# One list more in a graph kernel: the last body consumes a list too, and four pack buffers instead of three, loaded at the end of ScalarE's list steps

## The chip, the cores and the metric

The kernel runs on one core of a Trainium2 chip. The metric is the device time of one execution in microseconds (us). A profiled execution gives the trace, in which the span is the time from the first to the last instruction.

## The reference

A graph layer over 12500 nodes of 128 features and 412500 edges, sorted by target (`dst`), followed by a residual sum and a layer norm:

```python
x_i = x[src] * edge_weight[:, None]
x_j = x[dst]
h = relu(concatenate([x_i, x_j], axis=1) @ W1 + b1)
messages = h @ W2 + b2
out = zeros_like(x).at[dst].add(messages)
return layernorm(x + out)
```

## The kernel before, in words

**Tables.** W1 is split in two, so that the work of an edge becomes a sum of two rows: A = x @ W1[0:128] and B = x @ W1[128:256] + b1. Both tables are made once, in the first part of the execution, and kept in DRAM. B, and later a second copy of A (`A3_tab`), are held as three bf16 parts that add up to the f32 value. An edge is then relu(w * A[src] + B[dst]), and W2 is applied after the sum over edges of one target window.

**Standard blocks.** Most edges go through blocks of 1024 edges. For each block GpSimd (POOL) issues eight indirect DMAs (`gather`, L847), 128 rows of A each, into a ring of eight blocks; a gather of block s may only start when block s-8 has been used. SyncE (SP) loads the window of B and the positions of the targets. TensorE (PE) spreads B over the edges (`spread_window`, L1670), VectorE (DVE) computes w * A + B (`pre_hidden`, L1201, eight instructions), ScalarE (ACT) applies the relu (`hidden`, L979), PE sums over the edges (`sum_edges`, L1680), ACT copies the sum (`copy_sums`, L969 and L972), PE applies W2 (`messages`, L1688 and L1689), and DVE adds into `sumT` (`add_sums`, L1211).

**Lists.** The rest of the edges go through lists of 3840 edges whose A rows are not gathered by POOL. A list covers a stretch of targets; its edges are sorted into slots by source pair of chunks (the counting half: `ranks_before`, `find_places`, `place_loads`, `turn_slots`), and a body later the list is consumed in 13 packs. A pack is eight chunks of `A3_tab`, 768 KB, loaded from the queue of ScalarE (`load_pack`, L1023; the last pack has two loads, L1027 and L1029) into a ring of three buffers `a_pack`. PE selects rows with one-hot matrices (`gather_b`, L1755; `gather_a`, L1742), DVE adds (`add_slots`, L1404), ACT applies the relu (`hidden_slots`, L1016) and PE sums by target (`scatter_slots`, L1766). After the last pack a list is finished: `sum_list` (L1420, L1424), a diagonal by ACT (L1066), `finish_list` (L1775, L1776), `add_list` (L1433).

**Bodies.** The order of the work is written out by hand. 291 standard blocks are divided over 32 bodies, of nine blocks each and ten in bodies 0, 30 and 31. Body 0 counts list 0 and, between its blocks, makes `A3_tab` in 25 pieces ("quads"; piece numbers `i * QUADS // SIZES[0]`, all done by the end of the body). Bodies 1 to 29 count one list and consume another, body 30 only consumes, body 31 has standard blocks alone and finishes the last list: 30 lists. Within a consuming body, steps -2 to 13 of a list are laid over the blocks by `steps_in`: step j does the hidden and copies of one pack, and starts others. All engines run their instructions in program order, and a DMA that ACT issues stands in this order like any other instruction. In the last block of a body ACT does, in this order: `copy_sums` of the block before, `hidden`, then

```python
if 0 < k < LISTS and i == SIZES[k] - 1:
    for q in range(3):
        load_pack(k, 1, r, q)
for j in todo[:1]:
    step_list(k, 0, 1 - r, j)
...
    spread_one_hots(s + 2, (s + 2) % RING)
...
for j in todo[1:]:
    step_list(k, 0, 1 - r, j)
```

and then, in the next body, `copy_sums` of this last block, `hidden` of the new first block, and the first step of the next list. The burst of three loads fills the three buffers for the next list; the other ten packs are loaded one in each step.

## Time and profile before

| what | us |
|---|---|
| time, median of 3 runs (3162.07 to 3164.37) | 3162.6 |
| time of the profiled execution | 3162.14 |
| its span | 3160.4 |
| PE busy | 2636.9 |
| VectorE busy | 2457.9 |
| ScalarE busy | 1906.8 |
| GpSimd busy | 2241.8 |

The mean granted clock of TensorE in the span is 0.886 of full speed (2.4 GHz). Busy times are unions over the span; issuing a DMA is not counted as busy, except for the indirect ones of GpSimd. The profiled execution lies 0.5 us under the median of the runs.

### The profile page before, as it was taken

Reading aid. Unit: us, or ns where it says so; the run is one execution under the profiler, and the core shown is the slowest. Engines: PE = TensorE matmul, PEld = TensorE weight load, DVE = VectorE, ACT = ScalarE, POOL = GpSimd, SP = SyncE. Lnnn points to the kernel's source line nnn. Section 1 sums busy time; section 2 is a strip of 40 time slices with the busy share of each in tenths; the row PEclk is TensorE's granted clock in tenths of the full one; section 3 lists DMA queues with packets and bytes.
Section 4 is the critical chain, followed back from the end, with each engine's and each line's share of the span. In section 5 each row is a group of like instructions: output and inputs, shape, how many; then the busy total and the mean of one; then the engine's idle time right before and its main releaser. Section 6 shows DMA issues by size and latency. Waiting matters only on the chain.

```text
span 3160.4 us, 92952 instructions
## 1 busy us (share of the span) xinstructions
PE 2636.9 (83%) x32179; PEld 2439.5 (77%) x32179; DVE 2457.9 (78%) x7176; ACT 1906.8 (60%) x4077; POOL 2241.8 (71%) x2376
## 2 busy tenths in 40 slices
PE   6645789988999999888988899988888898888763
PEld 5434788888888888888888888888888788888752
DVE  3755788887888888888887888887878788886526
ACT  4434566666666666666666666666666566666527
POOL 2746677777777777777777777777777777777760
PEclk9755899999999999999999999999999999999755
DMA  8756888888888888888888878888878778888525
GB/s 244 251 157 177 234 232 237 232 224 221 238 230 232 230 234 245 243 226 241 226 224 226 226 219 227 242 236 223 224 220 234 213 215 243 231 224 231 136 57 162
DMA packets 892715, 692.62 MB, mean 219 GB/s; under 512 B 201024, under 2 KB 851646, under 8 KB 892151
## 3 DMA queue, kind: packets, MB, share of 16 engines
q10 hardware_dynamic: 392103, 299.89, 31.5%
q1 hardware_dynamic: 425680, 234.33, 28.8%
q0 software_dynamic: 74496, 152.72, 17.8%
q8 instruction: 258, 4.23, 0.6%
q14 instruction: 178, 1.46, 0.2%
HBM read 646.25 MB, written 40.35 MB: 217 GB/s over the span
## 4 chain that ended last, share of the span: by engine, by line
POOL 29%; DVE 27%; issue 16%; PE 15%; DMA 4%; ACT 3%; ACTq 2%; SPq 2%; DVEq 1%; POOLq 0%
POOL rows L847 29%; DVE arrays L1201 6%; DVE arrays L1404 5%; DVE spare L1356 4%; PE bank L1742 3%; PE bank L1680 3%; DVE arrays L1394 3%; PE bank L1766 2%; ACTq L1023 2%; DVE arrays L1190 2%; DVE arrays L1386 2%; PE bank L1755 2%; PE bank L1670 1%; DVE spare L1344 1%; DMA spare<-A_tab 1%
## 5 line engine op out<-in xcount | busy, mean ns | idle before, releaser
L847 POOL DMA_INDIRECT rows<-A_tab,src_now x2328 | 2223.9, 955 | 775.8 <-issue 700.9
L1201 DVE SCALAR_TENSOR_TENSOR arrays<-rows,meta_now,bank 128x128 f32<-128x128 f32 x2328 | 624.0, 338 | 158.9 <-issue 152.3
L1680 PE MATMUL bank<-arrays 128*128 128x64 f32 x4656 | 637.6, 296 | 24.1 <-DVE sumT L1211 12.3
L1680 PEld LDWEIGHTS bank<-arrays 128*128 128x128 f32 x4656 | 609.8, 211 | 33.6 <-issue 25.7
L979 ACT ACTIVATE arrays<-arrays 128x1024 f32<-128x1024 f32 x291 | 307.1, 1055 | 517.8 <-DVE arrays L1201 508.5
L1404 DVE SCALAR_TENSOR_TENSOR arrays<-bank,spare,arrays 128x128 f32<-128x128 f32 x1500 | 420.6, 340 | 239.0 <-PE bank L1742 218.4
L1742 PE MATMUL bank<-spare,arrays 128*128 128x128 bf16 x9000 | 588.5, 224 | 8.8 <-DVE arrays L1404 6.4
L1742 PEld LDWEIGHTS bank<-spare,arrays 128*128 128x128 bf16 x9000 | 554.0, 100 | 15.9 <-issue 11.1
L1766 PE MATMUL bank<-arrays 128*128 128x128 f32 x3000 | 444.3, 294 | 73.3 <-ACT arrays L1016 73.3
L1670 PE MATMUL bank<-b_part,spread 64*128 64x128 bf16 x6984 | 273.6, 230 | 214.5 <-DVE arrays L1201 177.3
L1766 PEld LDWEIGHTS bank<-arrays 128*128 128x128 f32 x3000 | 386.5, 201 | 82.9 <-issue 79.6
L1670 PEld LDWEIGHTS bank<-b_part,spread 64*128 64x128 bf16 x6984 | 225.5, 101 | 266.6 <-issue 228.6
L1010 ACT COPY arrays<-bank 128x512 f32<-128x512 f32 (+1 forms) x390 | 221.3, 568 | 273.1 <-PE bank L1755 245.8
L1755 PE MATMUL bank<-arrays 128*128 128x128 bf16 x4500 | 338.5, 228 | 7.9 <-ACT arrays L1002 7.1
L1016 ACT ACTIVATE arrays<-arrays 128x512 f32<-128x512 f32 (+1 forms) x390 | 233.8, 599 | 146.9 <-issue 125.2
L1755 PEld LDWEIGHTS bank<-arrays 128*128 128x128 bf16 x4500 | 288.2, 104 | 33.2 <-ACT arrays L1002 9.4
L997 ACT ACTIVATE arrays<-arrays,lane 128x512 bf16<-128x512 bf16 (+1 forms) x390 | 275.5, 707 | 9.5 <-DMA arrays<-slot_tab 9.5
L1356 DVE TENSOR_TENSOR spare<-spare,bank 128x1250 bf16<-128x1250 bf16 x180 | 260.3, 1446 | 0.0
L1386 DVE TENSOR_SCALAR arrays<-arrays,lane 128x512 bf16<-128x512 bf16 x780 | 249.2, 360 | 13.1 <-DMA arrays<-slot_tab 13.0
L1394 DVE TENSOR_TENSOR arrays<-bank,spare 128x512 f32<-128x512 f32 (+1 forms) x390 | 256.0, 656 | 0.0
L1002 ACT ACTIVATE arrays<-arrays 128x512 bf16<-128x512 bf16 (+1 forms) x390 | 239.3, 614 | 12.4
L957 ACT ACTIVATE apart<-at_row,spread_no 128x512 bf16<-128x512 bf16 x291 | 205.4, 706 | 32.9 <-DMA b_part<-B_tab 32.9
(156 smaller groups left out, 2842.6 us busy)
## 6 DMA issues: line engine op xcount, KB each, us to landing
spare<-A_tab ACTq DMA_DIRECT2D x360, 768.0 KB
arrays<-slot_tab SPq DMA_DIRECT2D x360, 256.0 KB
rows<-A_tab,src_now POOLq DMA_INDIRECT x2328
at_row<-at_tab SPq DMA_DIRECT2D x582, 64.0 KB
b_part<-B_tab SPq DMA_DIRECT2D x582, 48.0 KB
spare<-A_tab ACTq DMA_DIRECT2D x60, 192.0 KB
B_tab<-arrays SPq DMA_DIRECT2D x24, 384.0 KB, 2.8
A_tab<-spare SPq DMA_DIRECT2D x24, 384.0 KB, 2.8
```

The costliest lines, as they stand in the source:

```text
L847: nc.gpsimd.indirect_dma_start(out=rows[:, slot, t, :], out_offset=None, in_=A_tab, in_offset=bass.IndirectOffsetOnAxis(ap=src_now[:, slot ...
L979: nc.scalar.activation(here, here, ACT.Relu).then_inc(hid_ready, 1)
L1201: last = nc.vector.scalar_tensor_tensor(out=hid[:, slot % 2, t, :], in0=rows[:, slot, t, :], scalar=meta_now[:, slot % RING, 1, t:t + 1], ...
L1356: nc.vector.tensor_tensor(load[:, i % 2, 0:n, :, :], digits[:, i * SLICE:i * SLICE + n, :].unsqueeze(3).broadcast_to((P, n, KINDS, WORDS)) ...
L1386: last = nc.vector.tensor_scalar(a_spread[:, at_ring(r, q, 2), c, 0:n], slot_row[:, slot, 0, 0:n], lane[:, c:c + 1], None, ALU.is_equal)
L1394: nc.vector.tensor_tensor(slot_hot[:, at_ring(r, q, 3), 0:n, :], rank_ps.unsqueeze(1).broadcast_to((P, n, P)), slot_meta[:, r, 1, 4 * q:4 ...
L1404: last = nc.vector.scalar_tensor_tensor(out=here, in0=a_ps[:, j, :], scalar=slot_w[:, r, 4 * q + j:4 * q + j + 1], in1=here, op0=ALU.mult, ...
L1670: last = nc.tensor.matmul(pre_ps[:, h * HALF + i, :], spread[half, slot % 2, i, :], b_part[half, slot, part, :], start=(part == 0), stop=( ...
L1680: last = nc.tensor.matmul(win_ps[:, 0:WINDOW], hid[:, slot % 2, t, :], onehot[:, slot, t, :], start=(t == 0), stop=(t == TILES - 1))
L1742: last = nc.tensor.matmul(a_ps[:, j, :], a_spread[:, at_ring(r, q, 2), c, j * P:(j + 1) * P], a_pack[:, slot, 2 * j + c, part, :], start=( ...
L1755: last = nc.tensor.matmul(b_ps[:, j, :], b_spread[:, at_ring(r, q, 2), j * P:(j + 1) * P], b_list[:, r, part, :], start=(part == 0), stop= ...
L1766: last = nc.tensor.matmul(list_ps, slot_hid[:, at_ring(r, q, 4), j, :], slot_hot[:, at_ring(r, q, 3), j, :], start=(q == 0 and j == 0), st ...
```

## The change

There is one list more (31), and four standard blocks fewer (287). Body 0 has eight blocks, every other body nine; bodies 1 to 30 count one list and consume another, and body 31 consumes the last one. The last list is finished after the last block instead of in the first blocks of a body. The ring `a_pack` has four buffers instead of three, so the burst at the end of a body loads four packs; it stands at the end of ScalarE's work on the last block, and in a step the load stands last instead of first, and is for pack j+4 instead of j+3. In the general path, which does not run on these inputs, two semaphores become one.

```diff
-SPARE = 9728
+SPARE = 11264
...
-        LISTS = BODIES - 2
+        LISTS = BODIES - 1
...
-        SIZES[(n * (BODIES - 1)) % BODIES] += 1 if STD > BODIES * BODY else -1
-    STARTS = [sum(SIZES[0:k]) for k in range(BODIES)]
+        SIZES[(n * 5) % BODIES] += 1 if STD > BODIES * BODY else -1
+    STARTS = [sum(SIZES[0:k]) for k in range(BODIES)] + [STD - 1]
...
-        a_pack = in_list_room(3 * 12 * D).bitcast(BF16).rearrange("p (r c k d) -> p r c k d", r=3, c=8, k=3)
+        a_pack = in_list_room(4 * 12 * D).bitcast(BF16).rearrange("p (r c k d) -> p r c k d", r=4, c=8, k=3)
...
             def load_pack(k, d, r, q):
 
-                hold(act, a_gathered, of_list(k, d, PACKS, user_before(r, q, 3) + 1))
-                slot = at_ring(r, q, 3)
+                hold(act, a_gathered, of_list(k, d, PACKS, user_before(r, q, 4) + 1))
+                slot = at_ring(r, q, 4)
...
+            def spread_count(k):
+
+                act.wait_ge(list_counted, k - 1)
+                hold(act, list_turned, k - 2)
+                act.sem_inc(go, 1)
+                nc.scalar.activation(list_diag[:, :], ident[:, :], ACT.Copy,
+                                     scale=count_all[:, bass.ds(k + (STD - 2), 1)]).then_inc(list_diag_ready, 1)
+
             def step_list(k, d, r, j):
-                if 3 <= j + 3 < PACKS:
-                    load_pack(k, d, r, j + 3)
                 if 0 <= j - 1 < PACKS:
                     hidden_slots(k, d, r, j - 1)
                 if 0 <= j + 1 < PACKS:
                     copy_b(k, d, r, j + 1)
                 if j + 2 < PACKS:
                     spread_slots(k, d, r, j + 2)
+                if 4 <= j + 4 < PACKS:
+                    load_pack(k, d, r, j + 4)
...
                     if k == 1 and i == 0:
                         all_stored(act, A3_stored)
-                        for q in range(3):
+                        for q in range(4):
                             load_pack(1, 0, 0, q)
                     hidden(s, s % ROWS_RING)
-                    if 0 < k < LISTS and i == SIZES[k] - 1:
-                        for q in range(3):
-                            load_pack(k, 1, r, q)
...
                     for j in todo[1:]:
                         step_list(k, 0, 1 - r, j)
+                    if 0 < k < LISTS and i == SIZES[k] - 1:
+                        for q in range(4):
+                            load_pack(k, 1, r, q)
 
             def stretch():
...
                 copy_sums(STD - 1, (STD - 1) % RING)
+                spread_count(BODIES)
...
                 add_sums(STD - 1)
+                sum_list(BODIES, BODIES % 2)
                 dve.wait_ge(sum_added, STD)
+                add_list(BODIES)
                 dve.wait_ge(list_added, LISTS)
...
                 messages(STD - 1, (STD - 1) % RING)
+                pe.wait_ge(sum_added, STD)
+                finish_list(BODIES)
```

## Rows read from the trace of the kernel before

**Rows 1.** The page's chain that ended last, shares of the span by engine.

```profile
POOL 29%; DVE 27%; issue 16%; PE 15%; DMA 4%; ACT 3%; ACTq 2%; SPq 2%; DVEq 1%; POOLq 0%
```

**Rows 2.** Line L847, the gathers: min/median/max ns, starts; idle by releaser (us, times).

```profile
L847 POOL DMA_INDIRECT rows<-A_tab,src_now x2328: 940/944/1775, 72.2 to 3066.7; - x194
...
  issue: 700.9, 2295
```

**Rows 3.** Stretch of POOL by windows, L847 alone: length, busy (instructions), PEclk, DMA.

```profile
340.40:3067.70 2727.30, 2064.10 (x2176) 0.93 0.81 223
```

**Rows 4.** Timeline of POOL, its last long wait: start, us, what, idle before.

```profile
340.54 0.94 POOL L847 DMA_INDIRECT rows<-A_tab,src_now  x1 [6.96 <-DVE arrays L1201]
```

**Rows 5.** Windows: body 0, body 2, body 9, bodies 3 to 14, body 30.

```profile
182.70:312.70 130.00, 75.52 (x507) 64.00 (x505) 82.20 (x185) 56.73 (x110) 78.80 (x78) 0.50 0.65 180
...
405.70:495.00 89.30, 80.44 (x1021) 75.38 (x1020) 74.00 (x218) 56.25 (x120) 67.67 (x72) 0.92 0.84 227
...
1016.00:1101.20 85.20, 77.62 (x1020) 72.23 (x1020) 74.08 (x218) 56.13 (x120) 64.47 (x69) 0.96 0.85 236
...
495.00:1531.20 1036.20, 933.56 (x12218) 872.10 (x12217) 888.33 (x2593) 674.08 (x1440) 784.39 (x827) 0.96 0.85 233
...
2884.40:2979.30 94.90, 79.25 (x1003) 75.09 (x1002) 56.96 (x192) 59.15 (x127) 71.74 (x77) 0.90 0.73 200
```

**Rows 6.** Timeline of VectorE in body 0: starts of blocks 1, 2 and 3.

```profile
192.86 2.15 DVE L1201 SCALAR_TENSOR_TENSOR arrays<-rows,meta_now,bank 128x128 f32<-128x128 f32 x8
...
207.81 2.15 DVE L1201 SCALAR_TENSOR_TENSOR arrays<-rows,meta_now,bank 128x128 f32<-128x128 f32 x8
...
218.62 2.15 DVE L1201 SCALAR_TENSOR_TENSOR arrays<-rows,meta_now,bank 128x128 f32<-128x128 f32 x8
```

**Rows 7.** Timeline of ScalarE over the end of body 1; ACTq rows are DMA issues.

```profile
403.50 1.06 ACT L979 ACTIVATE arrays<-arrays 128x1024 f32<-128x1024 f32 x1 [1.57 <-DVE arrays L1201]
403.51 5.85 ACTq L1023 DMA_DIRECT2D spare<-A_tab  x3
409.40 0.63 ACT L1016 ACTIVATE arrays<-arrays 128x512 f32<-128x512 f32 x1 [4.84 <-issue]
...
411.41 0.40 ACT L1016 ACTIVATE arrays<-arrays 128x256 f32<-128x256 f32 x1
...
423.64 0.38 ACTq L1023 DMA_DIRECT2D spare<-A_tab  x1
```

**Rows 8.** Timeline of PE and VectorE over the same place.

```profile
410.18 2.97 PE L1766 MATMUL bank<-arrays 128*128 128x128 f32 x12 [2.89 <-ACT arrays L1016]
412.94 0.53 PE L1688 MATMUL bank<-win_sum,w_sb 128*128 128x64 f32 x2
...
426.74 2.14 DVE L1201 SCALAR_TENSOR_TENSOR arrays<-rows,meta_now,bank 128x128 f32<-128x128 f32 x8
```

**Rows 9.** Timelines of ScalarE and VectorE over the end of body 8.

```profile
1013.77 5.54 ACTq L1023 DMA_DIRECT2D spare<-A_tab  x3
1019.35 0.63 ACT L1016 ACTIVATE arrays<-arrays 128x512 f32<-128x512 f32 x1 [4.53 <-issue]
...
1032.62 2.14 DVE L1201 SCALAR_TENSOR_TENSOR arrays<-rows,meta_now,bank 128x128 f32<-128x128 f32 x8
```

**Rows 10.** The chain in order of time, its longest pieces: start, us, what.

```profile
404.60 4.76 ACTq L1023
...
1708.09 5.73 ACTq L1023
...
1798.28 5.13 ACTq L1023
```

**Rows 11.** Timelines of PE and VectorE in body 31: list finish, last block.

```profile
2987.34 0.77 PE L1775 MATMUL bank<-spare,w_sb 128*128 128x128 f32 x2 [0.64 <-ACT fold_count L972]
...
2991.78 0.29 DVE L1433 TENSOR_TENSOR sumT<-sumT,bank 128x128 f32 x1 [0.20 <-DVE sumT L1211]
...
3069.20 2.16 DVE L1201 SCALAR_TENSOR_TENSOR arrays<-rows,meta_now,bank 128x128 f32<-128x128 f32 x8 [7.71 <-issue]
```

More of the change, by code:

```diff
@@ L381, in gnn_kernel @@
         row_loaded = [sem(f"row_loaded{i}") for i in range(4)]
-        pack_loaded = [sem(f"pack_loaded{i}") for i in range(3)]
+        pack_loaded = [sem(f"pack_loaded{i}") for i in range(4)]
         b_list_loaded = sem("b_list_loaded")
@@ L409, in gnn_kernel @@
         tile_step = sem("tile_step")
-        a_landed = sem("a_landed")
-        b_landed = sem("b_landed")
+        pair_landed = sem("pair_landed")
         dst_turned = sem("dst_turned")
@@ L865, in general @@
                         out=a_rows, out_offset=None, in_=A_tab,
-                        in_offset=bass.IndirectOffsetOnAxis(ap=index_now[:, 0:1], axis=0)).then_inc(a_landed, DMA)
+                        in_offset=bass.IndirectOffsetOnAxis(ap=index_now[:, 0:1], axis=0)).then_inc(pair_landed, DMA)
                     nc.gpsimd.indirect_dma_start(
                         out=b_thirds, out_offset=None, in_=B_tab,
-                        in_offset=bass.IndirectOffsetOnAxis(ap=index_now[:, 1:2], axis=0)).then_inc(b_landed, DMA)
+                        in_offset=bass.IndirectOffsetOnAxis(ap=index_now[:, 1:2], axis=0)).then_inc(pair_landed, DMA)
                     pool.wait_ge(tile_step, TILE_STEPS * t + INDEX_STEP)
@@ L1062, in body @@
                     if finishes and i == 0:
-                        act.wait_ge(list_counted, k - 1)
-                        hold(act, list_turned, k - 2)
-                        act.sem_inc(go, 1)
-                        nc.scalar.activation(list_diag[:, :], ident[:, :], ACT.Copy,
-                                             scale=count_all[:, bass.ds(k + (STD - 2), 1)]).then_inc(list_diag_ready, 1)
+                        spread_count(k)
                     if not beyond(s + 2, STD):
@@ L1525, in general @@
                     assert taken[0] == INDEX_STEP
-                    dve.wait_ge(a_landed, DMA * t + DMA)
-                    dve.wait_ge(b_landed, DMA * t + DMA)
+                    dve.wait_ge(pair_landed, 2 * DMA * t + 2 * DMA)
                     then(nc.vector.tensor_tensor(b_rows, b_thirds[:, 0:D], b_thirds[:, D:2 * D], ALU.add))
@@ L1735, in gather_a @@
                 pe.wait_ge(a_spread_ready, of_list(k, d, PACKS, q + 1))
-                slot = at_ring(r, q, 3)
-                pe.wait_ge(pack_loaded[slot], landed_before(k, d, r, q, 3, landings))
+                slot = at_ring(r, q, 4)
+                pe.wait_ge(pack_loaded[slot], landed_before(k, d, r, q, 4, landings))
                 hold(pe, slot_z, of_list(k, d, PACKS, q))
```

## The prediction

> **What bounds the kernel now.** I read the chain of waits first, then POOL's gathers, then the bodies one by one, and last the place where one body meets the next. The chain gives POOL 29% of the span and "issue" 16% [rows 1]: look for a stretch in which POOL does nothing but go from one gather to the next. The line of the gathers shows it. A gather takes 944 ns, and of the idle time before gathers 700.9 us is "issue" in 2295 pieces, 0.3 us each: a fixed rhythm, not a wait [rows 2]. POOL's last long wait ends at 340.54 us, on a block that VectorE had not yet used [rows 4]. From there to the last gather it issues 2176 gathers, 272 blocks, in 2727.3 us, 10.03 us for a block or 90.2 for a body of nine [rows 3]. Nothing the other engines do can make the end come before POOL's.
>
> How far are the others from it? Bodies 3 to 14 take 1036.2 us together, 86.35 each [rows 5]. That is the pace of the chain through PE, VectorE and ScalarE while gathered blocks lie ready: VectorE started the stretch eight blocks behind POOL's gathers, gains 3.9 us a body, and so catches up some 20 bodies later (80 us over 3.9). So there are two limits close together: 90.2 a body for POOL, 86.35 for the chain. A change that makes the chain 3 us a body shorter brings nothing; one that makes it longer by more than 3.9 moves the bound, and every further microsecond counts about 30 times.
>
> **Where the chain waits.** Look at ScalarE at the end of body 1 [rows 7]. `hidden` starts at 403.50; the three pack issues begin at 403.51 and hold ScalarE's queue for 5.85 us; only at 409.40 does `hidden_slots` follow, idle 4.84 before it. PE had nothing to do for 2.89 and then starts the scatter [rows 8]. A single issue inside a step costs 0.38 [rows 7]. So it is the third of the burst that waits: 4.76 us of the 5.85 [rows 10]. The same piece stands in the chain 15 times (rows 10 show the first, the longest and the last), 2.52 to 5.73 us, on average 4.25. The first two issues go through, the third has to wait until the queue has worked off part of what it holds.
>
> **The change, part by part.**
>
> *Blocks and lists.* Four blocks fewer, 4 x 10.03 = 40 us of POOL. But POOL becomes continuous only when body 1's second block has been used, and that is now the gather of block 17 instead of 19: 270 blocks stay of 272, so only 20 us come from the end; the other two blocks leave body 0.
>
> *Body 0.* It loses two blocks but keeps its 25 quads. A block with three quads takes 14.95 (192.86 to 207.81), one with two 10.81 [rows 6]; so a quad is 4.14 and a block by itself 2.5. As a check, 25 x 4.14 + 10 x 2.5 = 128.5, and body 0 takes 130.0 [rows 5]. The saving is 2 x 2.5 = 5 us. Body 2 then starts at 405.7 - 5 = 400.7. Body 1's own burst of four, ahead of its first `hidden`, I cost at nothing: in that block the first step waits for the list's slots, which are asked for at the same time; without that cover it would be one fourth issue, 0.4 to 5.7 us, once.
>
> *Loads at the end of a step, for pack j+4.* In a step an issue costs 0.38 and no engine is seen waiting for a pack; a load that comes earlier to its buffer gains nothing. I take zero; the cover is the step's own wait for PE. Without it, ten times 0.4 us a body is the bound, and on the gain side the same 4 us, since no wait there is longer than the issue itself.
>
> *The burst: moved, and one longer.* Before: the relu, the burst, `hidden_slots` of pack 11, the spread of the block after next, `hidden_slots` of pack 12, then `copy_sums`, `hidden` and the first spread of the next list. After: the burst stands behind pack 12. What the burst used to delay (the scatter) is set free. What it now delays is behind it in the queue: `copy_sums` of the last block, the next `hidden`, the next list's first spread. `messages`, `sum_edges` and `gather_b` on PE all wait for these, and VectorE's next block for them.
>
> The sum from the start of `hidden` (call it h): the burst begins 1 us (the relu) + 2.0 (409.40 to 411.41) = 3.0 later [rows 7]. Its first three issues take 1.1 + 4.25 = 5.3 on average. The trace has no fourth issue. Its bounds are 0.4, if it passes as one in a step does [rows 7], and 5.73, the longest third [rows 10]. I take 4.7: the third is freed when part of the first pack has moved, the fourth needs one whole pack more, so it is nearest to the third's row and somewhat above its average. ScalarE is then free at h + 13.0, before at h + 5.3: 7.7 later. From there to VectorE's next block it took 426.74 - 409.40 = 17.3 [rows 7, 8]. Of this 409.40 to 412.94, 3.5, was `hidden_slots` and the scatter [rows 7, 8], which are now done during the burst; 0.6 comes in front of `messages` for the two short operations of `copy_sums`, an estimate from the 0.40 of a short one [rows 7]. So a body grows by 7.7 - 3.5 + 0.6 = 4.8 us.
>
> The clock adds to it. At the end of body 8, with the granted clock at 0.96 over the body, the same way took 1032.62 - 1019.35 = 13.3 [rows 5, 9]; in body 2, with 0.92, 17.3. The low stretches are at the 1.2 GHz level, after PE had idled for 2.89 [rows 8]. PE will now idle from the end of the scatter to h + 13.6, over 7 us. If the low level then covers every first block, a body gains at most about 2.1 us on the average mix; if the mix stays, nothing. I take half, 1.1. The Trainium skill (TensorE: Matmul & The Clock Gate, What's actually happening) says that the throttled state is the default and that activity releases it. That speaks against this change, since it lengthens an idle stretch; by it the sum would take the full 2.1 and give some 29 us more than my forecast.
>
> The Trainium skill has a rule that would let the fourth issue through: Perfetto Trace Analysis, What "DMA-bound" means, calls the profiled window of a DMA on its issuing engine descriptor generation and not data movement. By it the fourth would cost what the first does. The trace does not agree with that for a burst: issues of the same size take 0.38 alone and 4.76 as third [rows 7, 10].
>
> *The end.* The last list is finished after the last block: the last scatter 2.97 [rows 8], `finish_list` 0.77 and `add_list` 0.29 [rows 11], 4.0 together, on the path. The short copies between lie under one another; without that cover, 1 us more.
>
> **The sum.** Chain's body: 86.35 + 4.8 + 1.1 = 92.2, over POOL's 90.2. So the bound moves from POOL to the burst. 29 bodies from 400.7: 400.7 + 29 x 92.2 = 3074.5. Body 31 consumes without counting: VectorE has 57.0 us to do instead of 74.0 [rows 5]; I take 12 of these 17 off, 80, as an estimate. VectorE's last block ends at 3154.5, before at 3069.20 + 2.16 = 3071.4 [rows 11]: +83. With the end's 4: +87. The profiled execution's own time is 3162.14 (span 3160.4), 0.5 under the median of the runs: 3249 by it, 3250 against the median.
>
> **Rivals.**
>
> *POOL stays the bound (faster).* If the fourth issue costs 0.4, or what is behind the burst is not urgent, POOL ends it: 340.54 - 5 + 270 x 10.03 = 3043.6 for the last gather, 24 earlier, less the end's 4: 3142. VectorE still catches POOL by then if a body stays under (3043.6 + 4 - 80 - 400.7) / 29 = 88.5. For it: the burst no longer stands before the scatter, and the rule on issue windows. Against: the third issue's rows. It decides at 2.1 us added to a body.
>
> *The fourth waits half as long, 2.4.* 86.35 + 2.5 + 0.5 = 89.3 a body: 84 less than forecast, 3166, no clear change. Break-even is 89.2.
>
> *The fourth waits 5.7 and the clock is low in each first block.* 86.35 + 5.8 + 2.1 = 94.2: 58 more, 3308; beyond it, if PE's low stretches outlast the first block.
>
> **How the numbers follow.** The forecast with what lies around it (3222 to 3315) has 0.48; POOL as the bound, about 3142, 0.20; the half wait, 3150 to 3222, 0.22; above 3315, 0.10. A measurement of this kernel tells about 0.2% (6 us) from no change. Faster: 0.20 and 0.02 of the half wait, 0.22; same: 0.06 of the half wait; slower: the rest of it, 0.14, with 0.48 and 0.10, 0.72. The range runs from a little under POOL's floor, 3134, to 3315; the forecast's own is 3222 to 3315.
>
> **What would show it.** ScalarE's burst of four at the end of a body near 10 us; PE idle for 7 us or more before `messages`; bodies of about 92 us all through; POOL waiting for VectorE in every body instead of running on; the end of body 0 5 us earlier; a list finished 4 us behind the last block. Wrong would be the forecast if the burst took 6 us, or if bodies stay at 90.2 with POOL never waiting.

## The result, and the profile after

The changed kernel takes 3249.82 us (median of four runs, 3244.56 to 3269.89) against 3162.34 us before: a ratio of 1.0288, 95% interval 1.0244 to 1.0331. The change makes the kernel slower by 87.5 us. The profiled execution took 3244.56 us, its span is 3242.8. All ratios leave out slow executions, those over 1.5% above the fastest of the same kernel; there were only two, of the nine with PE kept busy below, whose median is over all nine.

The page's chain that ended last answers to [rows 1]: first the shares by engine, then by line.

```profile
DVE 46%; PE 25%; issue 10%; ACTq 8%; ACT 6%; DMA 3%; DVEq 2%; SPq 1%; POOL 0%; POOLq 0%
DVE arrays L1205 11%; DVE arrays L1408 8%; ACTq L1022 8%; DVE spare L1360 6%; PE bank L1747 5%; PE bank L1685 5%; DVE arrays L1398 5%; DVE arrays L1194 4%; DVE arrays L1390 4%; PE bank L1760 3%; PE bank L1675 3%; PE bank L1771 3%; DVE spare L1348 2%; DVE arrays L1357 2%; DVE arrays L1365 2%
```

POOL had 29% of the chain before and has nothing of it now. In its place stands `ACTq L1022` with 8%: one line, `load_pack`, on ScalarE's queue of DMA issues. 8% of 3242.8 is some 260 us, over 31 lists 8 us each. The waits of POOL say the same (what waited for what, us in total, times, longest):

```profile
POOL rows L846 <- issue: 683.8, 2205, 1.4
POOL rows L846 <- DMA src_now<-col_src: 91.6, 61, 23.9
POOL rows L846 <- DVE arrays L1205: 65.6, 29, 6.7
```

Before, "issue" stood ahead of nearly every gather [rows 2] and the last long wait for VectorE ended at 340.54 [rows 4]. Now 29 gathers wait for VectorE up to 6.7 us, and 61 for their indices, which SyncE fetches in its own order, each behind a wait for an older block. POOL is held back in body after body.

The windows answer to [rows 5]: body 2, bodies 2 to 29 together, body 31, and from VectorE's last block to the end (length; busy us of PE, PE's loads, VectorE, ScalarE, POOL; granted clock; DMA share; GB/s).

```profile
396.00:487.90 91.90, 79.91 (x1020) 74.70 (x1019) 73.79 (x217) 56.14 (x120) 68.28 (x73) 0.93 0.80 220
396.00:2984.00 2588.00, 2221.53 (x28506) 2074.93 (x28506) 2068.84 (x6049) 1572.85 (x3360) 1912.52 (x2017) 0.92 0.80 220
...
3076.70:3154.10 77.40, 69.93 (x922) 66.82 (x921) 51.12 (x177) 53.03 (x116) 18.60 (x20) 0.93 0.72 200
3154.10:3242.80 88.70, 33.01 (x148) 22.99 (x147) 55.53 (x283) 61.43 (x155) 0.00 (x0) 0.56 0.52 145
```

28 bodies take 2588.0 us, 92.4 each, over POOL's 90.2 [rows 3]. Before, body 9 took 85.2 and bodies 3 to 14 on average 86.35. The busy times hardly differ (VectorE 73.8 against 74.0): the six microseconds are waiting.

Where they stand is seen at the end of body 1, the place of [rows 7]. ScalarE's timeline:

```profile
393.77 1.06 ACT L978 ACTIVATE arrays<-arrays 128x1024 f32<-128x1024 f32 x1 [1.56 <-DVE arrays L1205]
...
396.18 1.11 ACTq L1022 DMA_DIRECT2D spare<-A_tab  x2
...
397.33 7.21 ACTq L1022 DMA_DIRECT2D spare<-A_tab  x2
404.64 0.21 ACT L968 COPY win_sum<-bank 128x64 f32<-128x64 f32 x1 [7.50 <-issue]
...
418.61 0.37 ACTq L1022 DMA_DIRECT2D spare<-A_tab  x1
```

`hidden` starts at 393.77; `hidden_slots`, which waited for the burst before, now follows it at once (394.74). The burst stands behind: two issues in 1.11 us, then two in 7.21. A lone issue in the next list's first step takes 0.37. Only at 404.64 does `copy_sums` run. The same place on PE and VectorE, as in [rows 8]:

```profile
397.39 1.56 PE L1771 MATMUL bank<-arrays 128*128 128x128 f32 x12
405.15 0.69 PE L1693 MATMUL bank<-win_sum,w_sb 128*128 128x64 f32 x2 [6.20 <-ACT fold_count L971]
...
408.85 3.67 PE L1685 MATMUL bank<-arrays 128*128 128x64 f32 x16
...
419.49 0.60 DVE L1205 SCALAR_TENSOR_TENSOR arrays<-rows,meta_now,bank 128x128 f32<-128x128 f32 x2
```

The scatter, 2.97 us long and late before, takes 1.56 and is early; PE then idles 6.20 us for `copy_sums`, and `messages` comes at 405.15. The sixteen matmuls of L1685 took 1.90 us just ahead of the idle stretch and take 3.67 behind it. VectorE's block starts 14.85 us after ScalarE is free. The chain in order of time over the burst separates the two held issues:

```profile
397.33 3.76 ACTq L1022
...
401.13 3.41 ACTq L1022
```

Over the 31 bursts of four in this trace the issues take 0.39, 0.65, 3.99 and 3.79 us on average.

### The profile page after: what moved, and what is told of

It reads as the page before. It is cut to its first block, busy times and chain, and to the rows that moved or that the text cites. A ratio compares the mean times of both kernels' runs of the same rounds, so it can differ in the third digit from the quotient of the medians.

```text
span 3242.8 us, 94008 instructions
## 1 busy us (share of the span) xinstructions
PE 2643.5 (82%) x32625; PEld 2445.6 (75%) x32625; DVE 2489.5 (77%) x7262; ACT 1925.7 (59%) x4119; POOL 2206.4 (68%) x2344
## 4 chain that ended last, share of the span: by engine, by line
DVE 46%; PE 25%; issue 10%; ACTq 8%; ACT 6%; DMA 3%; DVEq 2%; SPq 1%; POOL 0%; POOLq 0%
DVE arrays L1205 11%; DVE arrays L1408 8%; ACTq L1022 8%; DVE spare L1360 6%; PE bank L1747 5%; PE bank L1685 5%; DVE arrays L1398 5%; DVE arrays L1194 4%; DVE arrays L1390 4%; PE bank L1760 3%; PE bank L1675 3%; PE bank L1771 3%; DVE spare L1348 2%; DVE arrays L1357 2%; DVE arrays L1365 2%
## 5 line engine op out<-in xcount | busy, mean ns | idle before, releaser
L846 POOL DMA_INDIRECT rows<-A_tab,src_now x2296 | 2189.1, 953 | 845.1 <-issue 683.8
L1408 DVE SCALAR_TENSOR_TENSOR arrays<-bank,spare,arrays 128x128 f32<-128x128 f32 x1550 | 434.6, 340 | 288.7 <-PE bank L1747 256.9
L1685 PE MATMUL bank<-arrays 128*128 128x64 f32 x4592 | 625.3, 295 | 19.4 <-DVE spare L1381 9.9
L1747 PE MATMUL bank<-spare,arrays 128*128 128x128 bf16 x9300 | 611.1, 224 | 10.7 <-DVE arrays L1408 10.1
L1685 PEld LDWEIGHTS bank<-arrays 128*128 128x128 f32 x4592 | 598.6, 211 | 27.4 <-issue 17.0
L1747 PEld LDWEIGHTS bank<-spare,arrays 128*128 128x128 bf16 x9300 | 575.7, 101 | 18.6 <-issue 14.8
L1771 PE MATMUL bank<-arrays 128*128 128x128 f32 x3100 | 429.4, 283 | 0.0
L1771 PEld LDWEIGHTS bank<-arrays 128*128 128x128 f32 x3100 | 376.6, 192 | 3.1
L1760 PE MATMUL bank<-arrays 128*128 128x128 bf16 x4650 | 352.4, 229 | 4.3 <-ACT arrays L1001 4.2
L1693 PE MATMUL bank<-win_sum,w_sb 128*128 128x64 f32 x574 | 120.7, 295 | 268.1 <-ACT fold_count L971 265.7
L1760 PEld LDWEIGHTS bank<-arrays 128*128 128x128 bf16 x4650 | 300.6, 105 | 30.0 <-ACT arrays L1001 6.5
L1693 PEld LDWEIGHTS bank<-win_sum,w_sb 128*128 128x128 f32 x574 | 93.9, 206 | 299.8 <-ACT fold_count L971 296.7
```

The costliest lines, as they stand in the source:

```text
L846: nc.gpsimd.indirect_dma_start(out=rows[:, slot, t, :], out_offset=None, in_=A_tab, in_offset=bass.IndirectOffsetOnAxis(ap=src_now[:, slot ...
L1408: last = nc.vector.scalar_tensor_tensor(out=here, in0=a_ps[:, j, :], scalar=slot_w[:, r, 4 * q + j:4 * q + j + 1], in1=here, op0=ALU.mult, ...
L1685: last = nc.tensor.matmul(win_ps[:, 0:WINDOW], hid[:, slot % 2, t, :], onehot[:, slot, t, :], start=(t == 0), stop=(t == TILES - 1))
L1747: last = nc.tensor.matmul(a_ps[:, j, :], a_spread[:, at_ring(r, q, 2), c, j * P:(j + 1) * P], a_pack[:, slot, 2 * j + c, part, :], start=( ...
L1760: last = nc.tensor.matmul(b_ps[:, j, :], b_spread[:, at_ring(r, q, 2), j * P:(j + 1) * P], b_list[:, r, part, :], start=(part == 0), stop= ...
L1771: last = nc.tensor.matmul(list_ps, slot_hid[:, at_ring(r, q, 4), j, :], slot_hot[:, at_ring(r, q, 3), j, :], start=(q == 0 and j == 0), st ...
```

## The experiments

In each, what is changed is told against the kernel after. The windows of bodies 2 to 6 are the tool that separates the effects: there POOL is still ahead, so that the length is the chain's own.

**Lists alone.** Three pack buffers, the burst of three ahead of `hidden_slots`, and in a step the load first and for pack j+3, as before the change; the last body's list and four blocks fewer stay. The diff shows the buffers and the burst.

```diff
-        a_pack = in_list_room(4 * 12 * D)...   r=4
+        a_pack = in_list_room(3 * 12 * D)...   r=3
...
                     hidden(s, s % ROWS_RING)
+                    if 0 < k < LISTS and i == SIZES[k] - 1:
+                        for q in range(3):
+                            load_pack(k, 1, r, q)
...
-                    if 0 < k < LISTS and i == SIZES[k] - 1:
-                        for q in range(4):
-                            load_pack(k, 1, r, q)
```

> The blocks and lists of the changed kernel (287 blocks, 31 lists), with the packs as before: three buffers, burst of three right after hidden, loads first in a step. Theory (the fourth issue of the burst makes it slow): chain 86.4 us a body as before, so POOL ends it: 270 blocks x 10.03 from about 332, last gather near 3040, time 3130 to 3145. Rival 1 (the new place of the burst makes it slow): the same, 3130 to 3145. Rival 2 (the additional list and the last body make it slow): over 3200.

Measured: 3137.43 us, ratio 0.9918 (0.9901 to 0.9934). Faster by 25 us. The list part is not what costs.

**Packs alone.** The blocks and lists of before, with four buffers and the burst at the end of the steps.

```diff
-        LISTS = BODIES - 1
+        LISTS = BODIES - 2
```

> The packs of the changed kernel (four buffers, burst of four at the end of the last block's work, loads last in a step) on the blocks and lists of before (291 blocks, 30 lists). Theory: bodies 2 to 29 take 92.4 us each, body 30 about 85, body 31 about 50 without waiting for POOL: 3205 to 3225. Rival 1: the same. Rival 2 (lists): within 10 us of 3162.

Measured: 3236.39 us, ratio 1.0228 (1.0211 to 1.0246), 11 us above the range expected. The packs alone make the kernel slow. The two parts don't add up: the 25 us that the lists bring with three buffers are not there with four (3249.82 with them, 3236.39 without; the two profiled executions took 3244.56 and 3244.12). In these runs four gathered blocks less are worth something only where POOL sets the end.

**Three at the end.** The burst at its new place, with three buffers and three loads, and in a step the load last, for pack j+3.

```diff
                     if 0 < k < LISTS and i == SIZES[k] - 1:
-                        for q in range(4):
+                        for q in range(3):
                             load_pack(k, 1, r, q)
```

> The changed kernel with three buffers: the burst of three stands at the end of the last block's work, in a step the load of pack j+3 stands last. Theory (number of issues): ScalarE is free at about h + 7.5 where the burst of four left it at h + 10.8; with the scatter already done a body takes 86 to 89 us, POOL ends it, 3130 to 3150. Rival 1 (place): copy_sums and the next hidden still wait behind the burst, bodies stay at 91 or more, over 3200.

Measured: 3134.62 us, ratio 0.9916 (0.9900 to 0.9933). The place alone does no harm to the end, but it is not free: POOL, which had 29% of the chain before, stands nowhere in the page's chain of this kernel.

```profile
DVE 47%; PE 23%; issue 11%; ACT 7%; ACTq 5%; DMA 4%; DVEq 2%; SPq 1%
```

**Four early.** Four buffers, the burst ahead of `hidden_slots` as before.

```diff
                     hidden(s, s % ROWS_RING)
+                    if 0 < k < LISTS and i == SIZES[k] - 1:
+                        for q in range(4):
+                            load_pack(k, 1, r, q)
...
-                    if 0 < k < LISTS and i == SIZES[k] - 1:
-                        for q in range(4):
-                            load_pack(k, 1, r, q)
```

> The changed kernel with four buffers and its burst of four moved back to its old place, right after hidden and ahead of the list's last steps; in a step the load stays last, for pack j+4. Theory (number of issues): burst about 9 us, the scatter waits for it, bodies 90 to 92.5 us, 3185 to 3250. Rival 1 (place): bodies near 86.4, POOL ends it, 3130 to 3145.

Measured: 3247.15 us, ratio 1.0286 (1.0254 to 1.0317), as slow as the kernel after. The fourth load costs at either place. Here its issue takes 4.82 us on average and the third 3.81. ScalarE's timeline at the end of a body shows the burst as one row, 8.47 us, and `hidden_slots` behind it:

```profile
573.48 8.47 ACTq L1022 DMA_DIRECT2D spare<-A_tab  x4
581.99 0.63 ACT L1015 ACTIVATE arrays<-arrays 128x512 f32<-128x512 f32 x1 [7.46 <-issue]
```

The windows of bodies 2 to 6 price it: lists alone,

```profile
395.80:824.40 428.60, 384.75 (x5092) 360.39 (x5091) 369.99 (x1081) 281.12 (x600) 322.52 (x341) 0.97 0.85 235
```

three at the end,

```profile
396.40:839.90 443.50, 394.99 (x5092) 368.50 (x5092) 369.93 (x1081) 280.69 (x600) 335.60 (x354) 0.94 0.83 229
```

four early,

```profile
396.50:853.90 457.40, 389.60 (x5092) 364.99 (x5092) 369.87 (x1082) 280.94 (x600) 340.60 (x360) 0.94 0.82 222
```

and the kernel after.

```profile
396.00:859.30 463.30, 398.59 (x5092) 372.37 (x5091) 369.21 (x1081) 280.98 (x600) 340.92 (x360) 0.92 0.80 219
```

Divided by five: 85.7, 88.7, 91.5 and 92.7 us a body. Moving a burst of three to the end adds 3.0, the fourth load 4.0 more there; ahead of `hidden_slots` it adds 5.8. The price of the move looks like the clock's in part: with three at the end PE idles 2.1 to 4.6 us at the burst, and in all thirty bodies that follow one the granted clock of the next 15 us is 0.60 to 0.77. The execution of four early that was profiled is the fastest of its four, 3220.66 us.

The first two kernels end alike, at 3137 and 3135; in the others every microsecond counts in each body. What divides them is not POOL's 90.2 a body but some 88.5, since VectorE begins eight blocks behind POOL and has to catch up by the end. With three at the end bodies 2 to 30 take 88.6 each, and VectorE catches up only with the very last block: POOL's last gather ends at 3037.9, and VectorE starts that block at 3041.2.

**Loads one at a time.** Four buffers, no burst: each of the next list's first four loads stands at the end of one of the last four list steps.

```diff
                 if 4 <= j + 4 < PACKS:
                     load_pack(k, d, r, j + 4)
+                if 0 < k < LISTS:
+                    for q in range(4):
+                        if user_before(1 - r, q, 4) + PACKS == j:
+                            load_pack(k, 1, 1 - r, q)
...
-                    if 0 < k < LISTS and i == SIZES[k] - 1:
-                        for q in range(4):
-                            load_pack(k, 1, r, q)
```

> The kernel after, but the next list's first four pack loads are no longer issued together: one stands at the end of each of ScalarE's last four list steps, as soon as its buffer is free. Theory (the fourth load issued back to back with the others blocks ScalarE's queue, about 4 us for the third and 4 us for the fourth): with about 8 us between two loads no issue is held, each takes 0.4 to 0.6 us, the chain of a body falls under POOL's 90 us, POOL has no waits in the middle bodies and the time is 3125 to 3140 us, no better than three buffers at the end (3134.6), because POOL's gathers then set it. Rival A (four buffers cost in themselves, through the room they take or the traffic of 768 KB loads beside the gathers): 3220 to 3260. Rival B (an issue is held at any place while a gather is under way): issues of 2 us or more in every step and 3170 to 3260.

Measured: 3133.93 us, ratio 0.9904 (0.9886 to 0.9921). The same four buffers, the same bytes, 116 us less than the kernel after. ScalarE's timeline over the end of a body, where the burst was, shows four separate issues, none held:

```profile
633.52 0.37 ACTq L1022 DMA_DIRECT2D spare<-A_tab  x1
...
636.90 0.37 ACTq L1022 DMA_DIRECT2D spare<-A_tab  x1
...
640.65 0.45 ACTq L1022 DMA_DIRECT2D spare<-A_tab  x1
...
654.50 0.37 ACTq L1022 DMA_DIRECT2D spare<-A_tab  x1
```

Bodies 2 to 6 take 408.2 / 5 = 81.6 us at a granted clock of 1.00:

```profile
396.90:805.10 408.20, 371.28 (x5090) 348.22 (x5089) 370.07 (x1082) 282.34 (x600) 309.14 (x326) 1.00 0.89 243
```

So the burst costs 11.1 us a body in the kernel after (92.7 less 81.6). That the time is no better than with three at the end shows the other limit: chains of 82, 86 and 89 us a body end within 4 us of one another. The page's chain of this kernel names it, while the chain of 89 only just arrives there with POOL:

```profile
POOL 54%; issue 21%; DVE 11%; DMA 5%; PE 4%; SPq 3%; ACT 2%; POOLq 0%; DVEq 0%; ACTq 0%
```

**Half loads by rows.** Each pack load is cut into two DMAs of four chunks instead of one of eight: eight issues in a burst.

```diff
-                    act.dma_start(a_pack[:, slot, :, :, :]..., A3_rows[:, 8 * q:8 * q + 8, :])
+                    for h in range(2):
+                        act.dma_start(a_pack[:, slot, 4 * h:4 * h + 4, :, :]...,
+                                      A3_rows[:, 8 * q + 4 * h:8 * q + 4 * h + 4, :])
```

> The kernel after with each pack load cut into two DMAs of half the bytes: eight issues in a burst instead of four, the same bytes and packets. Theory (ScalarE's queue takes a fixed amount of outstanding data or packets, about two and a half of the loads, and holds an issue until room comes free): the burst is as long as before, 8 to 9.5 us from its first issue to its last, the waiting falls on the last three or four of the eight, and the time is 3235 to 3275 us. Rival A (the queue holds by the number of DMAs, two free and 4 us for each more): burst about 24 us, time above 3400 us. Rival B (the cost is the fixed price of an issue and falls or rises with its size alone): the issues are all alike, near 1 us, and the burst is 8 us with no step in it.

Measured: 3311.93 us, ratio 1.0472 (1.0447 to 1.0498): neither the theory's time nor that of a rival. The issues, averaged over the 31 bursts, are 0.39, 0.57, 0.73, 1.15, then 2.41, 1.89, 2.05 and 1.69. The held part, the last four, is 8.0 us, as the third and fourth together before (7.8): what the theory said. But the first four, two whole loads, take 2.8 instead of 1.0, and the burst from first issue to last 11.1 instead of 8.95. 2.2 us in 31 lists are 68, and 3250 + 68 = 3318. The bodies say the same: 2 to 29 take 94.5 us each instead of 92.4.

**Half loads by columns.** The same eight issues and bytes, but each takes half the columns of all eight chunks, so 1024 pieces of 384 bytes instead of 512 of 768.

```diff
-                        act.dma_start(a_pack[:, slot, 4 * h:4 * h + 4, :, :]...,
-                                      A3_rows[:, 8 * q + 4 * h:8 * q + 4 * h + 4, :])
+                        act.dma_start(a_pack[:, slot, :, :, :]...[:, :, 192 * h:192 * h + 192],
+                                      A3_rows[:, 8 * q:8 * q + 8, 192 * h:192 * h + 192])
```

> The kernel after with each pack load cut in two by columns instead of by rows as in the run with half loads: again eight issues in a burst and the same bytes in each, but 1024 packets of 384 bytes per issue instead of 512 of 768. Theory A (what the queue holds is counted in packets): the third issue of the eight is already held for 2 us or more, as the third of four is; if a packet costs what it did, each held issue takes 4 us and the burst 20 to 25 us, time above 3500 us; if a byte does, 2 us each, 12 to 15 us and 3340 to 3440 us. Theory B (it is counted in bytes): the first four pass at about 1 us or less, as with half loads, the fifth is the first that is held for 2 us, burst 10 to 12 us, time 3290 to 3340 us.

Measured: 3452.78 us, ratio 1.0928 (1.0879 to 1.0978), 13 us over the range given for counting in packets with the bytes setting the time, far over that for counting in bytes. The chain over one burst, first by rows (the second of the eight has gone by), then by columns:

```profile
490.93 0.52 ACTq L1023
491.48 0.94 ACTq L1023
492.46 2.35 ACTq L1023
```

```profile
500.49 3.74 ACTq L1023
504.26 2.31 ACTq L1023
506.61 2.20 ACTq L1023
```

By columns the third of eight is held already (on average 0.39 and 0.73, then 3.47, 2.68, 2.05, 2.26, 1.63, 2.15); by rows it passes in 0.5. At that point the same bytes have been issued, but twice the packets. The queues' packets and MB on the two pages, by rows and by columns, give the count:

```profile
q10 hardware_dynamic: 411079, 309.74, 31.7%
```

```profile
q10 hardware_dynamic: 792007, 309.74, 39.0%
```

The difference over 372 loads is 1024 packets a load. The traces of the packets say the same. If all packets of an issue are counted as issued at its end, then at the end of a held issue the packets not yet moved are on average 2520 to 2560 in the kernel after, 1780 to 1980 by rows and 2060 to 2360 by columns. In MB that is 1.9 to 2.0, 1.4 to 1.5, and 0.8 to 0.9. So ScalarE's queue takes about two thousand packets, whatever their size, and then an issue waits until older ones have moved. A fixed number of DMAs or of bytes is refuted. How long a held issue waits goes with the bytes: 3.8 to 4.0 us for 768 KB, and for 384 KB 1.7 to 2.4 by rows and 1.6 to 2.7 by columns, but for the first held one there (3.47). What other traffic adds to the wait was not tried.

**PE kept busy.** 112 extra matmuls whose result nobody reads stand on PE behind a list's last scatter.

```diff
                 if j == PACKS:
                     scatter_slots(k, d, r, PACKS - 1)
+                    if k < LISTS:
+                        for n in range(112):
+                            nc.tensor.matmul(a_ps[:, 3, :], ones_bf[:, :], upto[:, :], start=True, stop=True)
```

> The kernel after with 112 extra matmuls (128x128 bf16, results never read) on PE behind the last scatter of a list, so that PE works while ScalarE is held by its burst of loads. Theory (part of the cost is the clock: PE idles 6.2 us, falls to the low level and the next 13 us run slower): the low stretch is gone in most bodies, the first block of a body gets 1.5 to 2.5 us shorter, time 3175 to 3205 us. Rival A (the low clock costs nothing because DVE and not PE sets the next block): granted clock up, time within 10 us of the kernel after, 3240 to 3260. Rival B (the extra matmuls outlast the burst and delay the next block's): slower than 3260.

Measured: 3173.35 us (nine runs, 3133.99 to 3187.54), ratio to the kernel before 1.0006 (0.9971 to 1.0040): 76 us under the kernel after, by doing more work, and 2 us under the theory's range. The extra matmuls, and the sums of the next block, on PE:

```profile
580.60 6.42 PE L1795 MATMUL bank<-upto,ones_bf 128*128 128x128 bf16 x112
586.98 0.43 PE L1693 MATMUL bank<-win_sum,w_sb 128*128 128x64 f32 x2
...
589.09 2.00 PE L1685 MATMUL bank<-arrays 128*128 128x64 f32 x16
```

The burst of this body ended at 586.4; L1685, 3.67 us in the kernel after, takes 2.00. Windows of body 2 and of bodies 2 to 30:

```profile
395.60:483.70 88.10, 80.81 (x1133) 76.09 (x1132) 73.95 (x218) 56.17 (x120) 66.77 (x71) 1.00 0.85 230
395.60:3004.80 2609.20, 2389.79 (x32766) 2251.17 (x32765) 2144.94 (x6264) 1629.46 (x3479) 1974.19 (x2080) 0.98 0.82 226
```

29 bodies take 90.0 us each instead of 92.4, and 88.1 in body 2, where the clock was granted in full. The clock's share of a body is at least 2.4 us. It is not fully regained: behind 17 of the 30 bursts the granted clock stays at 1.00 for 15 us, and VectorE's next block then starts 8.8 to 10.2 us after the burst's end; behind the other 13 it takes 13.0 to 14.7, and in the kernel after 13.0 to 15.1 in all thirty. And 90.0 a body, though under POOL's 90.2, is over the 88.5. The burst is no shorter (9.5 us on average, 8.95 in the kernel after), so this mends only the second half of the damage.

**The burst on SyncE's queue.** The four loads are issued by SyncE, at the last block of the body (`load_first` is what `load_pack` does, on that queue).

```diff
                         open_list(k, 1, r)
+                        for q in range(4):
+                            load_first(k, r, q)
```

> The kernel after, but the burst of four loads at the end of a list is issued from SyncE's queue instead of ScalarE's, at the last block of a body, with the same bytes in the same order; the loads within the list stay with ScalarE. Theory (the price of the burst is that ScalarE's in-order queue is held for some 8 us and cannot start the next sums): SyncE is held instead, which runs three blocks ahead, the first block of a body falls from 23.5 to some 14 to 17 us, POOL sets the time: 3128 to 3145 us. Rival A (the cost is in the transfers, four of 768 KB at once beside the gathers, wherever they are issued): 3220 to 3260 us. Rival B (SyncE held delays the windows and metadata of the next blocks, a stall elsewhere): between, 3150 to 3220, with DVE or PE waiting on L638 or L621.

Measured: 3220.20 us, ratio 1.0180 (1.0163 to 1.0197). The theory's time is missed by 75 us; the hold went along with the burst. SyncE's queue, then VectorE at the next block:

```profile
578.15 9.90 SPq L677 DMA_DIRECT2D spare<-A_tab  x4
588.18 2.73 SPq L620 DMA_DIRECT2D meta_now<-col_meta  x1
...
600.66 0.69 DVE L1199 TENSOR_TENSOR arrays<-bank,meta_now 128x512 f32<-128x512 f32 x1 [8.77 <-DMA b_part<-B_tab]
```

Four issues hold SyncE for 9.90 us here (on average over the bodies 0.46, 0.98, 4.33 and 2.73 each), the metadata and window loads behind them come late, and VectorE waits for the window. In the kernel after it waits 15.1 us in all for windows, here

```profile
DVE arrays L1199 <- DMA b_part<-B_tab: 295.2, 32, 11.3
```

This is rival B, at the upper end of its range. The time alone would also fit rival A's lower end; the loads one at a time, which move the same bytes at no cost, speak against that.

**Other sizes, with the loads one at a time.** With the burst gone only POOL's blocks are in the way, so fewer blocks and more lists should pay. Three kernels, with the loads as above: 34 bodies (33 lists, 280 blocks) with a table of steps for eight blocks that pairs steps 1 and 2; 33 bodies (32 lists, 283 blocks); and 34 bodies again, both with a table for each size.

```diff
-BODY = 9
+BODY = 8
-            spread_out = ((-2, -1, 0), (1,), (2, 3), (4,), (5, 6), (7,), (8, 9), (10, 11), (12, 13))
+            nine = ((-2, -1, 0), (1,), (2, 3), (4,), (5, 6), (7,), (8, 9), (10, 11), (12, 13))
+            eight = ((-2, -1, 0), (1,), (2, 3), (4, 5), (6, 7), (8, 9), (10, 11), (12, 13))
+            spread_out = nine if 0 < k <= LISTS and SIZES[k] == 9 else eight
```

> As with the loads one at a time, and lists of eight blocks instead of nine (34 bodies, 33 lists), so that fewer gathers remain after the last list has been taken over and every body has fewer blocks for its list. Theory (with the burst gone only POOL's 10.03 us per block is left in the way; a body's chain is eight blocks and one list step of some 13 us more): 3060 to 3115 us, faster than before and than after. Rival (the sixteen steps of a list fit badly into eight blocks, and the chain of a body is 88 us or more for eight blocks): 3140 to 3200 us, no gain.

> Loads one at a time as in e5, and 33 bodies with 32 lists: nineteen bodies of nine blocks and fourteen of eight, 283 blocks in the place of 287; bodies of eight have the list steps as in nine with (4) and (5, 6), (7) joined to (4, 5), (6, 7). Theory (POOL's 10.03 us per block ends last, 4 blocks fewer): 3134 - 40, so 3090 to 3110 us. Rival (bodies of eight cost 83 us as in the last kernel, over POOL's 80, and what they lose the bodies of nine do not win back): 14 x 2.8 = 39 us lost, 3130 to 3145.

> As the kernel with 33 bodies, but 34 bodies with 33 lists, 280 blocks (eight bodies of nine blocks, 26 of eight), so the same sizes as in e8 and other list steps in both. Theory (e8 was slow because its bodies put two steps into most blocks and its bodies of nine had the table for eight): POOL's floor is 3134 - 70 = 3064, of which 26 x 2.8 = 73 us come back at worst: 3075 to 3140 us. Rival (the chain of a body of eight stays at 83 to 84 us whatever the table, because a list step and eight blocks need it): 3180 to 3210 as e8.

Measured: 3204.72 us, ratio 1.0135 (1.0115 to 1.0154), for 34 bodies with one table, a miss even of the rival's range, with bodies of eight of 82 to 85 us and some of 87 to 88; 3100.42, ratio 0.9800 (0.9784 to 0.9817), for 33 bodies, in the theory's range; 3136.66, ratio 0.9911 (0.9894 to 0.9927), for 34 with two tables, at the upper end of the theory's range. The kernel with 33 bodies beats both kernels of this study: 62 us under the one before, 149 under the one after. A body of nine and one of eight in its windows:

```profile
567.60:650.20 82.60, 74.19 (x986) 70.12 (x987) 73.81 (x217) 55.37 (x116) 62.49 (x67) 0.94 0.80 220
650.20:731.60 81.40, 74.11 (x1018) 69.47 (x1018) 74.15 (x218) 56.38 (x120) 61.59 (x66) 1.00 0.90 246
```

A body of eight is hardly shorter than one of nine, as it has the same list to work through. VectorE is busy for 74 us in both. A body of eight is 1 us or more over POOL's eight blocks (80.2), a body of nine 8 under its nine, and together they stay below: POOL has 43% of the page's chain and its last gather ends at 3007.8, 1.6 us before VectorE's last block starts. With 34 bodies the bodies of eight are too many: VectorE waits 219 us (one table) and 175 (two) for windows from SyncE, against 43 in the run with 32 bodies and 112 with 33, and POOL waits again. Whether SyncE or PE is the first cause there wasn't tried.

## Why the prediction was right, and where it was not

The direction, the mechanism and the time were forecast: POOL gives up the bound, the fourth load of a burst costs ScalarE some 4 us more in each body, and 3249 us by the profiled execution's own time against 3244.56. That the sum came so close is partly luck, as several terms missed in opposite directions: body 2 starts 4.7 us earlier than forecast, 29 bodies take 6.9 longer, body 31 takes 2.6 less and the end 4.3 less.

- **Two close limits.** Shown, but the line between them was told in two ways. "Longer by more than 3.9 moves the bound", to POOL's 90.2, is wrong; the 88.5 worked out under the first rival holds. Chains of 82 and 86 us a body end at 3134 and 3137 with POOL in the page's chain, and 88.6 ends at 3135 without it (three at the end): that kernel lies on the line by chance. Over bodies 2 to 30 the first two take 88.6 and 88.7 as well, the pace that POOL leaves them. In the profiled executions 90.0 takes 3173 (PE kept busy), 91.6 takes 3221 (four early) and 92.4 takes 3245 (the kernel after); 3134 and 29 times what a body has over 88.6 would be 3175, 3221 and 3244. The first rival's 3142 was for a kernel in which the burst costs little; the runs put this floor at 3134.
- **The fourth issue.** Forecast 4.7 us, measured 3.79 on average. "Somewhat above" the third was wrong here: the fourth is held as long as the third (3.99); only with the burst of four early is it a microsecond above. The third itself was taken too long: 4.25 is the mean of the 15 that stood in the chain, over all 30 bursts of the kernel before it is 3.98. The half wait of the second rival is excluded.
- **Where the burst starts.** Forecast 3.0 us after the start of `hidden`; it stood at 396.18 - 393.77 = 2.41. The 3.0 is where `hidden_slots` of pack 12 starts, and it does (396.73); but the first two issues stand ahead of its row, while ScalarE still works on what comes before it. With the shorter burst ScalarE was free 10.9 us after `hidden` in the body shown (404.64), not 13.0. PE's idle time, forecast at over 7 us, is 6.20 there and 6.9 on average.
- **The clock.** Forecast 1.1 of at most 2.1 us. This is the term mis-sized the other way, and its bound of 2.1 was too low as well: the low level covers most of the way to the next block in every body. In the 15 us behind each of the thirty bursts the granted clock is 0.57 to 0.68, where before it was 0.54 to 1.00. The granted clock over bodies 2 to 29 is 0.92, and in the body shown 0.59 just behind the burst, so mostly the 1.2 GHz level:

```profile
404.60:419.60 15.00, 14.10 (x127) 12.83 (x127) 6.89 (x17) 8.51 (x20) 11.34 (x13) 0.59 0.88 249
```

  The run with PE kept busy measures at least 2.4 us a body. The Trainium skill (TensorE: Matmul & The Clock Gate, What's actually happening) says that the throttled state is the default and activity releases it; the trace agrees, as the extra matmuls raise the granted clock from 0.92 to 0.98. Some two microseconds less until ScalarE is free, and more than one more of low clock, make the body's 92.4 look like the forecast's 92.2; that they cancel is luck.
- **Body 0.** Forecast 5 us less. Body 2 starts at 396.0 instead of 405.7. Of these 9.7, body 0 gave 6.6 (123.4 for 130.0), the work ahead of it 2.0 and body 1 1.1. The 2.0 is none of the change's: the first block starts between 176.8 and 182.7 in the kernels run here.
- **Body 31.** Forecast 80, measured 77.4.
- **The end.** Forecast 4 us longer, measured 88.7 from VectorE's last block to the end of the span, where it was 89.0 before. The last addition into `sumT` ends 7.5 us after that block, before 6.8: later by 0.7, not 4. On PE, and on VectorE:

```profile
3155.32 1.97 PE L1685 MATMUL bank<-arrays 128*128 128x64 f32 x16
3157.13 1.56 PE L1771 MATMUL bank<-arrays 128*128 128x128 f32 x12
...
3161.32 0.29 DVE L1437 TENSOR_TENSOR sumT<-sumT,bank 128x128 f32 x1 [1.61 <-PE bank L1781]
```

  A first scatter of eight lies under `hidden`'s relu, the last one takes 1.56 us and not 2.97, and the block's own sixteen matmuls take 1.97 us, since PE had been busy with the list up to there; before they took 3.65 behind an idle stretch. So the clock gave back most of what the finish adds.
- **Loads inside the steps at nothing.** They take 0.39 us each on average, as in [rows 7], and no engine is seen waiting for a pack.

The step that a reader could have taken further is the one on the burst's replacement: the trace of before showed that a lone issue takes 0.38 and a third 4.76 [rows 7, 10]. It points to the version with the loads one at a time, in which four buffers cost nothing.

## What to carry to other kernels

A DMA issue can hold the engine that makes it: where several large loads stand together on the queue of an engine that also computes, compare the duration of each issue, and if the third takes ten times the first, put the loads apart, each where its buffer comes free, rather than move the group. When two limits lie within a few per cent, find both before the change; here nothing that shortened the chain below some 88.5 us a body paid until POOL had fewer blocks to gather as well, and that line lay under POOL's own 90.2, as the chain started behind and had to catch up. And an idle stretch of PE can be paid twice, in itself and in the clock behind it.

## What the runs showed of the hardware

- ScalarE's queue of DMA issues lets about two thousand packets go and then holds ScalarE (means of 31 bursts): two loads of 1024 pieces of 768 bytes in 1.0 us, the third and fourth for 3.99 and 3.79; four halves of 512 pieces pass at 1.15 us or less, the fifth is held 2.41; of halves with 1024 pieces of 384 bytes the third is held 3.47. The held time goes with the bytes that have to move first: 3.8 to 4.0 us for 768 KB, mostly 1.6 to 2.7 for 384 KB in either cut. SyncE's queue, too, holds the third and fourth of four (4.33 and 2.73 us on average, 9.90 for the four in the body shown). The Trainium skill (Perfetto Trace Analysis, What "DMA-bound" means) reads the window of a DMA on the issuing engine as descriptor generation and not data movement; the issues of equal size that take 0.37 alone and 3.76 in a burst don't agree with that.
- PE at a granted 0.59 behind an idle stretch of 6.20 us took 3.67 us for sixteen matmuls that took 1.90 ahead of it. 112 matmuls in the idle stretch of each of 30 bodies, 6.42 us of work, raised the granted clock of the bodies from 0.92 to 0.98 and made the whole kernel 76 us shorter.
